# A four-layer decoder on eight cores: a norm moved into the attention ahead of it, contexts and a weight fold made early, and the top-k's picks and ends rearranged

**Profile.** The page is one execution under the profiler, slowest core; times in us unless marked ns, Lnnn a source line. Parts: engine busy times, 40 slices in busy tenths (PEclk is TensorE's granted clock), DMA queues, the critical chain, the costliest instruction groups (busy, mean ns, idle before and its releaser), DMA issues. The chain is left out here.

```text
span 1849.4 us, 40532 instructions; the slowest of 8 cores (1829.8 to 1849.4 us)
## 1 busy us (share of the span) xinstructions
PE 1615.0 (87%) x16290; PEld 1281.1 (69%) x16290; DVE 1215.2 (66%) x2568; ACT 1013.3 (55%) x1794; POOL 700.2 (38%) x638
## 2 busy tenths in 40 slices
PE   5999759998899989799999999999978756677887
PEld 2565537676789955599999999998857524643685
DVE  2777757754377766487888788788823469544473
ACT  2655336565678844387777777777633232112552
POOL 4185168863979844222231222222100232112310
PEclk9999879998999999899999999999988867698877
DMA  2000033311112000421222222122043020000200
GB/s 70 2 2 2 2 120 131 126 38 47 65 63 72 32 7 2 108 65 64 65 70 66 69 65 65 64 65 64 15 119 74 1 76 13 13 1 1 89 14 4
DMA packets 49172, 93.86 MB, mean 51 GB/s; under 512 B 12949, under 2 KB 31904, under 8 KB 48986
## 3 DMA queue, kind: packets, MB, share of 16 engines
q1 hardware_dynamic: 44122, 87.89, 14.9%
q10 hardware_dynamic: 4864, 3.38, 0.8%
HBM read 91.06 MB, written 0.20 MB: 49 GB/s over the span
## 5 line engine op out<-in xcount | busy, mean ns | idle before, releaser
L2573 ACT COPY x_sc<-ps 125x448 f32<-125x448 f32 x432 | 229.2, 533 | 151.9 <-PE ps L2433 128.5
L2465 PE MATMUL ps<-x_tok,x_sc 125*64 125x97 f32 x5184 | 264.3, 252 | 17.5 <-ACT x_sc L2578 16.9
L2641 DVE TENSOR_TENSOR x_sc<-x_sc,ps 125x896 f32<-125x896 f32 x216 | 218.8, 1083 | 70.4 <-PE ps L2446 70.4
L2465 PEld LDWEIGHTS ps<-x_tok,x_sc 125*64 125x64 f32 x5184 | 238.3, 140 | 25.4 <-issue 23.3
L2538 POOL TENSOR_TENSOR x_diag<-ident,x_negmax 112x448 fp32r<-112x448 f32 x36 | 33.6, 934 | 489.2 <-DVE x_negmax L2633 489.2
L2578 ACT ACTIVATE x_sc<-x_sc 125x896 f32<-125x896 f32 x216 | 190.5, 949 | 21.2 <-DVE x_sc L2641 21.0
L2431 PE MATMUL ps<-x_q_high,x_k_high 96*125 96x448 f32 x432 | 166.3, 385 | 4.4 <-DVE x_q_low L2616 2.5
L1828 POOL TENSOR_TENSOR f_h_low<-f_h,f_h_high 128x448 fp32r<-128x448 f32 x128 | 154.8, 1230 | 35.0 <-ACT f_h_high L1864 33.8
L2624 DVE TENSOR_TENSOR x_top<-x_top,x_sc 125x896 f32<-125x896 f32 x144 | 157.3, 1092 | 15.5 <-DVE x_top L2624 0.5
L2433 PE MATMUL ps<-x_q_high,x_k_low 96*125 96x448 f32 x432 | 159.5, 369 | 0.0
L2432 PE MATMUL ps<-x_q_low,x_k_high 96*125 96x448 f32 x432 | 159.4, 369 | 0.0
(11 more groups left out here) (577 smaller groups left out, 3709.2 us busy)
## 6 DMA issues: line engine op xcount, KB each, us to landing
x_tok<-in_ctx SPq DMA_DIRECT2D x36, 568.4 KB
x_kT<-in_ctxT SPq DMA_DIRECT2D x36, 562.5 KB, 4.2
x_raw<-in_ctx SPq DMA_DIRECT2D x32, 568.4 KB
f_gates<-gate_rows SPq DMA_DIRECT2D x8, 896.0 KB, 4.5
f_w<-in_L_ffn_ew SPq DMA_DIRECT2D x16, 256.0 KB, 6.5
f_raw<-in_L_ffn_WfcT SPq DMA_DIRECT2D x10, 256.0 KB, 3.7
f_raw<-in_L_ffn_WprojT SPq DMA_DIRECT2D x10, 256.0 KB, 5.0
x_top_tok<-in_ctx SPq DMA_DIRECT2D x4, 568.4 KB
```

The source lines that it names most:

```text
L2465: last = nc.tensor.matmul(mixed_of[side(j), k, 0:DC + 1], sc[:, n % 2, c, at:at + SIDE], tok[:, n % CONTEXTS, c, :], start=(c == 0 and k = ...
L2573: nc.scalar.copy(sc[:, n % 2, c, 0:R], g.ps[0:LP, c % RING, 0:R]).then_inc(s["copied"], 1)
L2641: nc.vector.tensor_tensor(part, part, under(g.ps[0:LP, SHIFTS, 0:R], CE), ALU.add).then_inc(s["shifted"], 1)
```

**Old kernel.**

| what | before |
|---|---|
| profiled execution, its own time | 1851.09 us |
| its span on the slowest core | 1849.4 us |
| TensorE busy | 1615.0 us (87%) |
| VectorE busy | 1215.2 us (66%) |
| first cross attention: end of the last add ahead of it to its first scores | 230.4 to 261.8 us |
| second cross attention: end of the last add ahead of it to its weight fold | 740.5 to 757.0 us |
| its key weights `x_wkT`, 192 KB, from issue (741.62 us) to landing | 14.9 us |
| second layer's attention, one tile's step; VectorE idle in it | 2.85 us; 0.92 us |
| top-k, first transposed queries to the last kept mix | 1486.2 to 1619.4 us |
| VectorE busy from 1500 to 1600 us | 96.44 of 100 us |
| granted TensorE clock, 1587 to 1606 us | 0.50 |

**Computes.**

```python
    x = x + _L0_attn_ref(_layernorm(x, axis=-1), ...)
    x = x + _L0_xattn_ref(_layernorm(x, axis=-1), ctx_768, ...)     # one head; norms both inputs again
    x = x + _L0_ffn_ref(_layernorm(x, axis=-1), ...)
    x = x + _L1_attn_ref(_layernorm(x, axis=-1), ...)               # 8 heads of 16
    x = x + _L1_xattn_ref(_layernorm(x, axis=-1), ctx_768, ...)     # 8 heads of 64 over 1500 keys
    ...
    x = x + _L2_xattn_ref(_layernorm(x, axis=-1), ctx_768, ...)     # starts as below
    ...
        Q = (x_text @ Wq).reshape(Bb, Tt, H, DH)                    # H = 4, DH = 32
        K = (x_vision @ Wk).reshape(Bb, Gg, H, DH)
        scores = jnp.einsum('bthd,bghd->bhtg', Q, K) / np.sqrt(DH).astype(np.float32)
        topv, topi = jax.lax.top_k(scores, K_TOP)                   # K_TOP = 32 of 1500
        probs = jax.nn.softmax(topv, axis=-1)
        attn = jnp.zeros_like(scores).at[bi, hi, ti, topi].set(probs)
        attn_mean = attn.mean(axis=1)
        V = x_vision @ Wv
        c_t = jnp.einsum('btg,bgd->btd', attn_mean, V)
```

**Change tried.** Five contexts (before: four) are fetched at the start of the first attention into a buffer that lives through both first sublayers. The weight fold of the first cross attention loses its stage and becomes part of the attention's: TensorE does it ahead of the queries, VectorE between the moments of the first and of the second pair of contexts, in banks 6 and 7 of PSUM. The norm ahead of the second layer's cross attention is made for tiles 0 to 11 inside the attention before it, on VectorE and GpSimd; its own stage makes the last four. In the top-k the first scores go ahead of the second tile's queries; ScalarE and not VectorE makes the picks and copies the mix; the first part of each sequence's product is done right after the mix before it; the last group's exponentials and subtraction go in two halves; warm-up matmuls stand ahead of the last two products (9 and 10) and behind the weights' fold (7).

```diff
+class FirstContexts:
+    def __init__(self, nc, g):
+        self.nc, self.g, self.held = nc, g, ExitStack()
+        self.raw = self.held.enter_context(nc.sbuf_tensor("x0_raw", [LP, FETCHED, LC, DC + 1], F32))
+        self.arrived = [nc.alloc_semaphore(f"x0_early_{m}") for m in range(FETCHED)]
+    def fetch(self, eng):
+        for m in range(FETCHED):
+            eng.dma_start(self.raw[:, m, :, :], self.g.ctx[m, :, :, :]).then_inc(self.arrived[m], 16)
...
@@ wide_attention
+        @block.sync
+        def _(sp):
+            contexts.fetch(sp)
@@ head_attention(..., next_groups=(0,)), called for a1 with NORM_GROUPS[:-1]; NORM_GROUPS = (0, 4, 8, 12, 14)
+        norm = EarlyNorm(nc, g, s, next_groups)
+        group_ending = {h.stop - 1: n for n, h in enumerate(norm.groups)}
+        ended = range(next_groups[-1])
...
             for n in range(1, STEPS):
+                if n - 8 in group_ending:
+                    norm.tile_rstd(pool, None, group_ending[n - 8])
                 keys(n)
...
+                if n - 5 in ended:
+                    norm.tile_stats(dve, n - 5)
+                if n - 6 in ended:
+                    norm.tile_mean(dve, n - 6)
+                if n - 8 in group_ending:
+                    norm.tile_normal(dve, group_ending[n - 8])
@@ cross_with
     normalize(nc, g, f"{name}_norm", g.x, loads, ahead=[
...
-        (tok[:, 0, :, :], g.ctx[0, :, :, :], early[2])])
+        (tok[:, 0, :, :], g.ctx[0, :, :, :], early[2])], done=NORM_GROUPS[-2] if loads else 0)
@@ normed_cross: the stage x0_weights goes, its work is class Fold
-        (bo[:], row(w["L0_xattn_bo"]))], twice=True, done=NORM_GROUPS[-1],
-        ahead=[(raw[:, m, :, :], g.ctx[m, :, :, :], early[m]) for m in range(FETCHED)])
+        (bo[:], row(w["L0_xattn_bo"]))], twice=True, done=NORM_GROUPS[-1])
...
-RAW, TOK, FETCHED = 6, 8, 4
+RAW, TOK, FETCHED = 6, 8, 5
@@ normed_attend
+            fold.tensor(pe)
             for n in range(g.NB):
                 nc.tensor.matmul(queries_of(n), wqk[:], g.block_of(g.xnT, n), start=True, stop=True)\
...
-            link(nc.gpsimd.memset(qT[:], 0.0))
+            link(nc.gpsimd.memset(qT[:, :, :, S:HALF], 0.0))
...
-            over_steps((0, query_max), (-5, next_apply), (-3, add), (3, lambda i: measure(i, 0)), (-1, normalize_mix),
+            over_steps((2, fold_once), (0, query_max), (-5, next_apply), (-3, add), (3, lambda i: measure(i, 0)), (-1, normalize_mix),
                        (-3, next_measure), (3, lambda i: measure(i, 1)), (3, deviation), (-3, next_gather))
@@ sparse_scores, TensorE
+            def mix(i, b):
+                n = TB * i + b
+                if n == g.B - 2:
+                    pe.wait_ge(s["best_summed"], groups_of(n).stop)
+                    keep_busy(nc, g, KJ, 9)
+                if n == g.B - 1:
+                    pe.wait_ge(s["best"], ROUNDS * GROUPS)
+                    keep_busy(nc, g, KJ, 10)
+                for part in range(1 if n > 0 else 0, len(parts_of(n))):
+                    product(n, part)
...
                 last.then_inc(s["mixed"], 1)
+                if n + 1 < g.B:
+                    product(n + 1, 0)
...
             queries(0)
-            queries(1)
             pe.wait_ge(s["set"], 1)
             scores(0, 0, 0)
+            queries(1)
             scores(0, 0, 1)
@@ sparse_scores, ScalarE
+                if n == GROUPS - 1:
+                    for lo, hi in HALVES:
+                        part = rest[:, b, r, lo * LP:hi * LP]
+                        nc.scalar.activation(part, part, ACT.Exp, bias=negmax[:, b, r:r + 1]).then_inc(s["last_rest"], 1)
+                    return
...
+            def make_picks(n):
+                act.wait_ge(s["set"], 7)
+                act.wait_ge(s["inverse"], n + 1)
+                for q in range(done_picks(n - 1) if n else 0, done_picks(n)):
+                    out, ones, scale = pick_part(q)
+                    nc.scalar.mul(out, ones, scale).then_inc(s["pick"], 1)
...
                 if exists(-1):
+                    make_picks(TB * i + b - 1)
                     keep_weights(i - 1 + b, 1 - b)
+                    keep_mixed(i - 1 + b, 1 - b)
@@ sparse_scores, VectorE
-                for q in range(done_picks(n - 1) if n else 0, done_picks(n)):
-                    out, ones, scale = pick_part(q)
-                    nc.vector.tensor_scalar(out, ones, scale, None, ALU.mult).then_inc(s["pick"], 1)
...
-            dve.wait_ge(s["rest_exps"], GROUPS)
-            nc.vector.tensor_tensor(kept_of(GROUPS - 1), kept_of(GROUPS - 1), rest[:, 1, 0, :], ALU.subtract)\
-                .then_inc(s["last_chosen"], 1)
-            keep_mixed(g.T - 1, 1)
+            for half, (lo, hi) in enumerate(HALVES):
+                dve.wait_ge(s["last_rest"], half + 1)
+                part = kept_of(GROUPS - 1)[:, lo * LP:hi * LP]
+                nc.vector.tensor_tensor(part, part, rest[:, 1, 0, lo * LP:hi * LP], ALU.subtract)\
+                    .then_inc(s["last_chosen"], 1)
@@ mod_features, the stage of the weights
                     last.then_inc(s["made"], 1)
+                    keep_busy(nc, g, IDLE_BANK, 7)
```

More of the change, by code:

```diff
@@ L619, with close, wide_attention @@
 NORM_GROUPS = (0, 4, 8, 12, 14)
-def wide_attention(nc, g, w, sb):
+class FirstContexts:
[6 more added lines that the diff above has]
+            eng.dma_start(self.raw[:, m, :, :], self.g.ctx[m, :, :, :]).then_inc(self.arrived[m], 16)
+    def close(self):
+        self.held.close()
+        clear(self.nc, self.arrived)
+def wide_attention(nc, g, w, sb, contexts):
     H, DH, C, SIDE = 16, 64, 8, 64
@@ L993, in _, with head_attention @@
             a.drain(a.vector, dve)
-def head_attention(nc, g, sb, name, qT, kT, head_scale, lhs, wv, bias, wo, bo4, H, DH):
+def head_attention(nc, g, sb, name, qT, kT, head_scale, lhs, wv, bias, wo, bo4, H, DH, next_groups=(0,)):
     C, SIDE = 8, 64
@@ L1037, in _ @@
             for n in range(1, STEPS):
+                if n - 8 in group_ending:
+                    norm.tile_rstd(pool, None, group_ending[n - 8])
                 keys(n)
+            for n in range(STEPS, STEPS + 4):
+                if n - 8 in group_ending:
+                    norm.tile_rstd(pool, None, group_ending[n - 8])
         @block.tensor
@@ L1313, in _ @@
                 nc.scalar.copy(qT[:, b * g.W:(b + 1) * g.W], g.ps[:, b, 0:g.W]).then_inc(s["kept"], 1)
-    head_attention(nc, g, sb, "a1", qT, kT, heads[:], g.xnT, wkv[:, 1, :], None, wo[:], None, H, DH)
+    head_attention(nc, g, sb, "a1", qT, kT, heads[:], g.xnT, wkv[:, 1, :], None, wo[:], None, H, DH, NORM_GROUPS[:-1])
 def scaled_attention(nc, g, w, sb):
@@ L2774, in cross_with, with normed_cross @@
     clear(nc, early)
-def normed_cross(nc, g, w, sb):
+def normed_cross(nc, g, w, sb, contexts):
     wv, wkT, wvT = sb("x0_wv", [DC, D]), sb("x0_wkT", [D, DC]), sb("x0_wvT", [D, DC + 1])
@@ new lines, in normed_cross, with __init__, tensor, vector @@
+    class Fold:
+        SIGNALS = ("fold_made", "fold_kept", "fold_steps", "fold_mixed", "fold_wqk", "folded")
+        BANK = 6
+        def __init__(self, s):
+            self.s = s
+        def tensor(self, pe):
+            s, one, two = self.s, g.ps[:, self.BANK, :], g.ps[:, self.BANK + 1, :]
+            nc.tensor.matmul(one[:, 0:1], wv[:], b2[:], start=True, stop=True).then_inc(s["fold_made"], 1)
+            pe.wait_ge(s["fold_kept"], 1)
+            nc.tensor.matmul(two[:, 0:DC], wqT[:], wkT[:], start=True, stop=True).then_inc(s["fold_mixed"], 1)
+            nc.tensor.matmul(two[0:DC + 1, 128:128 + D], wvT[:], wo[:], start=True, stop=True).then_inc(s["fold_mixed"], 1)
+            pe.wait_ge(s["fold_wqk"], 1)
+            nc.tensor.matmul(one[0:DC, 0:1], wkT[:], bq[:], start=True, stop=False)
+            nc.tensor.matmul(one[0:DC, 0:1], wqk[:], b1[:], start=False, stop=True).then_inc(s["fold_mixed"], 1)
+            pe.wait_ge(s["folded"], 1)
+        def vector(self, dve):
+            s, one, two = self.s, g.ps[:, self.BANK, :], g.ps[:, self.BANK + 1, :]
+            link = in_order(dve, s["fold_steps"])
@@ L2820, in _ @@
             link(nc.vector.tensor_scalar(wvT[:, 0:DC], wvT[:, 0:DC], value_mean[:, 0:1], None, ALU.subtract))
[L2821 to L2825, removed]
+            nc.vector.tensor_tensor(wvT[:, DC:DC + 1], one[:, 0:1], bv[:], ALU.add).then_inc(s["fold_kept"], 1)
+            dve.wait_ge(s["fold_mixed"], 2)
+            nc.vector.tensor_copy(wqk[:], two[:, 0:DC]).then_inc(s["fold_wqk"], 1)
+            dve.wait_ge(s["fold_mixed"], 3)
+            link(nc.vector.tensor_copy(q_col[:], one[0:DC, 0:1]))
             link(nc.vector.tensor_scalar(wqk[:], wqk[:], g1[:, 0:1], None, ALU.mult))
-            link(nc.vector.tensor_copy(wvo[:], g.ps[0:DC + 1, 2, 0:D]))
-    normed_attend(nc, g, sb, raw, early, wqk, q_col, wvo, bo)
-    clear(nc, early)
-RAW, TOK, FETCHED = 6, 8, 4
+            nc.vector.tensor_copy(wvo[:], two[0:DC + 1, 128:128 + D]).then_inc(s["folded"], 1)
```

(61 more changed lines are left out.)

11 lines of the change are left out of this document (5 added, 6 removed).

**Outcome.** The kernel now needs 0.62% less time.

The changed kernel takes 1846.05 us (median of 21 runs) beside 1856.85 us of the kernel before (21 runs on the same chips). The ratio is 0.9938, with a 95% interval of 0.9915 to 0.9962: faster by 0.6%, between 7 and 16 us, some 11.5 us in the middle. The profiled execution took 1837.25 us. In these programs TensorE's clock is disturbed in some executions on one die; the comparisons leave them out.

The account below looks back on a forecast made before the run. The prediction took the kernel as a chain of stages ending one after another, so each stage's saving reaches the end whole. From about 1851 us, -5 + 1.5 - 10.5 = -14 gave 1837 us, 8 in 10 between 1822 and 1850.

Parts of the forecast that it names:

- First cross attention, counted as 5 us: First cross attention: early contexts let moments run at once and the first fetch start earlier; 5 of 6 us saved.
- Second layer, counted as plus 1.5 us: Second layer's norm moved into the attention: its stage keeps its length, VectorE's added work mostly fits idle time; plus 1.5 us.
- Top-k, counted as 10 or 11 us: Top-k, led by VectorE: picks on ScalarE save about 5.5 us, the shorter end some 5 us; 10 or 11 in all.
- The forecast's 5.5 us for all nine picks: Top-k picks: 3.85 us for three, 0.7 us for each earlier three; on ScalarE all leave the path, about 5.5 us.
- The strongest way to the other side: Twelve attention steps lengthen by 0.7 us each, warm-up matmuls cost what the halves save; three sum to nothing, 1856 us.

**Why the prediction was right in its sum and not in its terms.**

The forecast was 1837 us from about 1851, a gain of 14 us; the measured gain is 0.6% with an interval of 7 to 16 us, about 11.5 us, and the measured time is 1846.05 us. Of the 9 us between forecast and median some 6 are its starting point: 1851 us was one profiled execution, and the kernel before has a median of 1856.85 us. That the changed kernel's profiled execution took 1837.25 us is chance. The gain came out near in part by luck: the second layer cost 3.8 us more than was counted, and the first cross attention made up 1.6 us of them. The main cause of the gain is two parts of the change of about the same size: the first cross attention alone gives 0.9955 of the time before, the top-k alone 0.9943. Their product is 0.9898, some 19 us. Part of that is missing from the whole, as the norm made early in the second layer costs time, 5.3 us by the trace; the 2 us left are within the intervals. The 5.3 us come from putting the norm back into its own stage, which shortened the three stretches around it from 78.8 to 73.5 us.

- **First cross attention, counted as 5 us: right, and a little low.** It gave 6.6 us, with contexts already in SBUF and the fold between the moments of the first two pairs. Early contexts alone gave 4.7 of them: VectorE no longer waits for contexts on their way (2.35 and 1.60 us in two of its waits before), and the first interval between scores fell from 12.55 to 9.2 us on the median core, with the fold moved as well to 8.45 us. The forecast's picture, that the fold's time itself is saved, was the smaller half: with the fold in its own stage and the contexts early the first scores came 28.3 us after the first load, with the fold moved 28.1 us, since the scores need what is folded.
- **Second layer, counted as plus 1.5 us: this is the step that failed.** The forecast said that the stage of the norm keeps its length, that VectorE's new work fits its idle 0.92 us of each step, and so that the attention grows by 1.5 us. The attention grew by 4.0 us on every core (52.2 to 56.2 us). Two of them are not VectorE's: GpSimd made 1/sqrt(variance) of a group ahead of the next tile's keys, so keys came late and two of the sixteen steps took 3.84 instead of 2.85 us; with the root put behind the keys the attention took 54.2 us. Of the rest, 0.9 us is VectorE's norm of four tiles, which took 2.52 us beside GpSimd's multiplication and 1.11 us alone, and 1.0 us the last group's norm behind the last tile. The stage behind it did get shorter, from 9.8 to 7.9 us, and then loads ended it: on every core no engine worked for the last 2.8 to 5.3 us of it. The forecast had read one core on which the weights landed 14.9 us after their issue; on three of eight cores load to fold took 15.3 to 16.1 us, on five it took 9.7 to 10.3 us, the length that the norm's own work gives it. And the shortened stage left TensorE idle: the fold that took 1.99 us at full clock with the norm in its stage took 3.70 us at half clock (granted 0.50) with the norm moved out, and fold to first scores 14.7 instead of 11.4 us. Against the kernel with the norm back in its stage that is +3.9 - 1.9 + 3.3 = 5.3 us. Against the profile of before it is 3.4 us, as three of its cores had the late weights and the slow fold already.
- **Top-k, counted as 10 or 11 us: right in kind, with the end put too high.** The picks had held VectorE for 3.85 us beside GpSimd's subtraction; made by ScalarE they take 1.06 us. The forecast's 5.5 us for all nine picks (its terms add up to 5.3) came as 4.7 us at the search's end when only they were moved, but the stage gained 2.3 us, because TensorE's third product (15.36 us at half clock) starts only 2.3 us earlier and leads from there. The whole part, with a third of that product done ahead, gave 8.9 us alone, 6.4 of them in the search and 2.5 behind it, where the forecast had some 5; in three more kernels with the same top-k it gave 5.3 (the changed kernel), 7.9 and 10.4 us. By its total, 0.9943 of the time before, it is worth some 10.5 us, with an interval of 6 to 16. What goes with the differences is TensorE's clock: 117.3 us on a core whose granted clock was 1.00 in the last 17 us, 130.7 us on one where it was 0.50 from 1537 to 1572 us. On that core the products held up even the search: ScalarE copies the mix ahead of the exponential on which VectorE's next share of sums waits, and VectorE stood 1.46 us for it. The forecast counted VectorE as leading until the last search. That fails where TensorE is slow early: on the 2 of 32 cores where the first sequence's product ran at half clock the search took 107.8 us, on the other thirty 100.5 to 103.9 us, and what sets those 3.4 us apart is open.
- **The strongest way to the other side** named twelve attention steps longer by 0.7 us each. The lengthening came, but as two steps of 1.0 us behind GpSimd's roots and one stretch of 0.9 us. The other half, warm-up matmuls that eat what the halves save, was not tried alone. Its 1856 us also does not follow from its own terms: three parts that sum to nothing leave the 1851 us that the forecast started from.

Left open: from the load of the router's weights in the second layer's feed-forward to the top-k's weight fold, work that the change does not touch, the median core of the profiled execution took 3.5 us longer (126.7 for 123.2 us); in the other kernels it took 123.8 to 125.6 us.

**What to carry to other kernels.**

When work is moved into a loop to use one engine's idle time, look at what stands behind it in program order on every engine that gets a share of it: two roots of one microsecond each ahead of the keys cost the loop two microseconds, and behind them none. Before a stage is emptied, look on all cores at what ends it, and count the TensorE clock that its busy work kept up. When a copy is moved to an engine that also feeds the leading one, the leading engine can come to wait for whatever that copy waits for.

**What the runs showed of the hardware.**

- One top-k program took 117.3 to 130.7 us on different cores with the granted TensorE clock, where the old order took 131.6 to 132.5 us on the eight cores of before and up to 135.6 us in the kernel with only the contexts fetched early. The same 48 matmuls took 5.34 us on one core and 10.17 us on another. An order whose end leans on TensorE inherits more of this spread: behind the search it took 16.8 to 24.4 us, the old order 24.3 to 25.6 us.
- One program's weight fold took 1.99 us for its first half on a core where TensorE had idled 0.50 us ahead of it, and 3.69 us on one where it had idled 6.18 us.
- VectorE's `tensor_scalar` from SBUF was held by a GpSimd instruction that ran at the same time: the longest of the nine picks took 3.29 us where the median took 0.25 us, ending within 0.1 us of GpSimd's instruction; four tiles' norm took 2.52 us beside GpSimd and 1.11 us alone. Not every overlap did it: on one core the four took 1.10 us although GpSimd multiplied beside the last of them, and that multiplication took 1.86 instead of 1.68 us. The Trainium skill, page "GPSIMD Engine Reference", section "Key points", says that GpSimd shares its SBUF interfaces with VectorE, with contention for VectorE instructions in a two-port mode or with two SBUF inputs. The trace agrees in that some instructions were held (3.29 us for 0.25) and others not; which mode the held ones ran in it does not show. `max` and `match_replace` beside the same subtraction kept their 1.72 and 1.71 us.
